# Moving one broadcast product from VectorE to GpSimd in the first layer of a spline graph network

## The diff under test

In the 12 base pairs VectorE still makes both masks, but writes `hi` to a buffer in SBUF of its own, and GpSimd makes the product behind its two `spread` operations of the same pair. The two blocks of the first pair (`OB - 2`, `OB - 1`) and the later rounds keep `spread_piece` on VectorE. The buffer `spread` is renamed `ov_spread`.

```diff
+        hi_ready = sem("hi_ready")
+        hi_sb = sb("hi1", [P, NT], F32, c)
...
                 dve.wait_ge(s_added, it + 1)
-                spread_piece(ch, it, 0, s_spread)
+                b = bass.ds(it, 1)
+                nc.vector.tensor_tensor(hot[:, 0, :], iota_ps, g["ov_lo"][:, b].to_broadcast([P, P]), ALU.is_equal)
+                nc.vector.tensor_tensor(hi_sb[:, :], iota[:, 0:NT], g["ov_hi"][:, b].to_broadcast([P, NT]), ALU.is_equal).then_inc(hi_ready, 1)
...
-            start, per = ch.n, HATS + 3
+            start, per = ch.n, HATS + 2
...
             with pool.Fori(0, PAIRS) as it:
                 for u in range(2):
                     spread(it + 2, base_c(it, u), u, u, TPB, of_block, NQ)
+                hold(pool, hi_ready, it + 1, held["pool"])
+                b = bass.ds(it, 1)
+                nc.gpsimd.tensor_tensor(ov_spread[:, 0], over[:, b, :].to_broadcast([P, NT, F]),
+                                        hi_sb[:, :].unsqueeze(2).to_broadcast([P, NT, F]), ALU.mult).then_inc(s_spread, 1)
```

More of the change, by code:

```diff
@@ L690, in first_layer @@
         ovn, ov_i = sb("ovn", [P, ROUNDS], F32, c), sb("ov_i", [P, ROUNDS], I32, c)
-        hot, spread = sb("ov_hot", [P, 2, P], F32, c), sb("ov_spread", [P, 2, NT, F], F32, c)
+        hot, ov_spread = sb("ov_hot", [P, 2, P], F32, c), sb("ov_spread", [P, 2, NT, F], F32, c)
         sum_ps = ps("sum_ps", [P, 2, 512], F32, c)
@@ L705, in first_layer @@
             "turned_copied1", "dve_c")]
-        mini_ready, mini_taken, rec_clear = sem("mini_ready"), sem("mini_taken"), sem("rec_clear")
+        mini_ready, mini_taken, rec_clear, hi_ready = sem("mini_ready"), sem("mini_taken"), sem("rec_clear"), sem("hi_ready")
+        hi_sb = sb("hi1", [P, NT], F32, c)
         dve_o, s_spread, s_added, s_spread_last, s_added_all, s_dve = [sem(n + "one") for n in (
@@ L840, in spread_piece @@
                 ch.need(t)
-                nc.vector.tensor_tensor(spread[:, v], over[:, b, :].to_broadcast([P, NT, F]),
+                nc.vector.tensor_tensor(ov_spread[:, v], over[:, b, :].to_broadcast([P, NT, F]),
                                         hi[:, v, :].unsqueeze(2).to_broadcast([P, NT, F]), ALU.mult).then_inc(done, 1)
@@ L984, in add_piece @@
                     last = nc.tensor.matmul(add_ps[:, b0 * F:b1 * F], hot[:, v, :],
-                                            spread[:, v, b0:b1, :].rearrange("p t f -> p (t f)"), start=first, stop=done is s_added_all)
+                                            ov_spread[:, v, b0:b1, :].rearrange("p t f -> p (t f)"), start=first, stop=done is s_added_all)
                 if some[-1] == banks[-1]:
```

## The program it belongs to

```python
def spline_conv(x, row, col, basis, idx, W, b):
    z = jnp.einsum('ni,kio->nko', x, W).reshape(N * K, Fout)
    gathered = z[col[:, None] * K + idx]
    msg = jnp.einsum('es,eso->eo', basis, gathered)
    out = jax.ops.segment_sum(msg, row, num_segments=N)
    deg = jax.ops.segment_sum(jnp.ones_like(msg[:, 0]), row, num_segments=N)
    return out / jnp.maximum(deg, 1.0)[:, None] + b
...
basis, idx = spline_basis(pseudo)               # degree 1, KS = 5, D = 3, S = 8 corners
h = jnp.ones((N, 1), x.dtype)
h = jax.nn.elu(spline_conv(h, row, col, basis, idx, stn1_w, stn1_b))    # first layer, 64 features
h = jax.nn.elu(spline_conv(h, row, col, basis, idx, stn2_w, stn2_b))
h = jax.nn.elu(h @ stn3_w + stn3_b)
t = h @ stn4_w + stn4_b
new_pseudo = jnp.clip(pseudo + t[col] - t[row], 0.0, 1.0)
basis2, idx2 = spline_basis(new_pseudo)
...
x = _layernorm(x + spline_conv(x, row, col, basis2, idx2, conv_w, conv_b), axis=-1)
```

## Where the time went without the edit

| | us |
|---|---|
| median of 3 runs | 2998.2 (2997.16 to 3000.08) |
| profiled execution, its own time | 3003.78 |
| span of its trace | 3002.0 |
| stretch of the product's instructions, first to last start | 1122.7 to 1216.0 |

### Its profile

The page is one execution under the profiler, slowest core; times in us unless marked ns, Lnnn a source line. Parts: engine busy times, 40 slices in busy tenths (PEclk is TensorE's granted clock), DMA queues, the critical chain, the costliest instruction groups (busy, mean ns, idle before and its releaser), DMA issues. The chain is left out here.

```text
span 3002.0 us, 71831 instructions
## 1 busy us (share of the span) xinstructions
PE 2061.8 (69%) x24833; PEld 1701.3 (57%) x24833; DVE 1872.9 (62%) x5327; ACT 1185.7 (39%) x1896; POOL 2063.1 (69%) x2099
## 2 busy tenths in 40 slices
PE   4666555555555037378787777777778877999997
PEld 4566555444555024256565566565566656888885
DVE  8888777667775138454544455445455448888885
ACT  3444333333343044232333322333223336666664
POOL 1777777777777753377777777777777727888872
PEclk7555555555555559789999999899998969999998
DMA  2000000000000020132222222222222213222221
GB/s 104 4 3 3 3 3 3 3 3 3 3 3 3 3 52 2 49 49 55 55 50 56 47 56 55 49 56 47 56 55 49 57 28 47 32 32 33 32 32 22
DMA packets 217166, 97.18 MB, mean 32 GB/s; under 512 B 194238, under 2 KB 197668, under 8 KB 216736
## 3 DMA queue, kind: packets, MB, share of 16 engines
q0 software_dynamic: 63904, 47.85, 9.5%
q1 hardware_dynamic: 152824, 44.10, 6.4%
q10 hardware_dynamic: 260, 2.56, 0.2%
HBM read 69.77 MB, written 24.97 MB: 32 GB/s over the span
## 5 line engine op out<-in xcount | busy, mean ns | idle before, releaser
L275 POOL DMA_INDIRECT slots<-record,slot_i x784 | 759.7, 969 | 305.5 <-issue 246.3
L1633 POOL DMA_INDIRECT feattwo<-table,index x800 | 757.8, 947 | 258.9 <-issue 239.1
L1523 PE MATMUL agg_pstwo<-aparttwo,basistwo 128*125 128x256 f32 x1600 | 442.6, 438 | 224.8 <-DVE aparttwo L1352 134.6
L1523 PEld LDWEIGHTS agg_pstwo<-aparttwo,basistwo 128*125 128x125 f32 x1600 | 341.5, 220 | 322.0 <-issue 258.1
L535 PE MATMUL lookup<-places,hot_t 128*128 128x75 f32 x1568 | 343.0, 407 | 109.4 <-ACT hot_t L601 109.4
L1352 DVE TENSOR_TENSOR aparttwo<-feattwo,factorstwo 128x1024 f32<-128x1024 f32 x200 | 243.4, 1217 | 266.0 <-DMA feattwo<-table,index 265.8
L535 PEld LDWEIGHTS lookup<-places,hot_t 128*128 128x128 f32 x1568 | 325.2, 314 | 131.6 <-issue 131.6
L1441 ACT COPY aggtwo<-agg_pstwo 125x1024 f32<-125x1024 f32 x200 | 202.4, 1012 | 489.3 <-PE agg_pstwo L1523 489.3
L1541 PE MATMUL rows_pstwo<-aggtwo,wttwo 125*64 125x64 f32 x9728 | 294.3, 222 | 53.3 <-ACT aggtwo L1447 18.6
L1541 PEld LDWEIGHTS rows_pstwo<-aggtwo,wttwo 125*64 125x64 f32 x9728 | 288.8, 138 | 70.4 <-issue 70.4
L526 PE MATMUL row_bc<-ident_h,col_labels 128*128 128x128 f16 x791 | 103.4, 307 | 260.7 <-ACT col_labels L574 260.6
(11 more groups left out here) (327 smaller groups left out, 3731.9 us busy)
## 6 DMA issues: line engine op xcount, KB each, us to landing
feattwo<-table,index POOLq DMA_INDIRECT x800, 2.5
x_slots<-x_part SPq DMA_DIRECT2D x25, 512.0 KB
apart<-x_slots SPq DMA_DIRECT2D x400, 32.0 KB
slots<-record,slot_i POOLq DMA_INDIRECT x784, 2.1
slots<-zeros SPq DMA_DIRECT2D x1, 5544.0 KB, 21.8
apart_o<-x_slots SPq DMA_DIRECT2D x208, 8.0 KB
extra<-t_nodes,t_index POOLq DMA_INDIRECT x192
rec<-slots SPq DMA_DIRECT2D x12, 224.0 KB, 2.5
```

The lines of the kernel that those rows point to most:

```text
L275: pool.indirect_dma_start(slots, bass.IndirectOffsetOnAxis(ap=slot_i[:, u, j:j + 1], axis=0), record[:, u, j, :], None).then_inc(sent[u], 16)
L1523: last = nc.tensor.matmul(agg_ps[:K, at, j * NQ * F:(j + 1) * NQ * F], basis[:, i % 2, j, :], apart[:, i % 2, j].rearrange("p q f -> p (q ...
L1633: pool.indirect_dma_start(feat[:, h.feat, j, :], None, table, bass.IndirectOffsetOnAxis(ap=index[:, h.feat, j:j + 1], axis=0)).then_inc(ca ...
```

## On the chip

Change in run time: +0.78%.

The changed kernel takes 3025.5 us (median of 4 runs, 3017.67 to 3028.18) against 2999.1 us for the kernel before beside it: a ratio of 1.0078 [1.0057, 1.0099], slower by about 23 us by the ratio (the medians lie 26.4 us apart). The forecast was 3008.5 us with a range up to 3018. The profiled execution was the shortest of the four, 3017.67 us with a span of 3015.9 us.

The account below looks back on a forecast made before the run. TensorE's order was taken to bound the base pairs: the product's branch grows 1.46 us, less 0.60 us of slack, 0.86 us a pair. Over 12 pairs 10.3 us on top of 2998.2 us gives 3008.5 us, range 3002.5 to 3018.

Parts of the forecast that it names:

- TensorE's order sets the pace of a pair: In the base pairs, TensorE's order was taken to set the pace, 7.73 us from one pair's masks to the next.
- the way through the product had only 0.60 us of slack behind ScalarE's copies: At the weighing: it starts at 1205.09, the product's branch ends at 1204.49, so 0.60 us of slack.
- The product's length on GpSimd: In each base pair: 1272 ns for 640 elements scaled to 1600, an estimated 3.18 us against 1.82 us on VectorE.
- GpSimd is free when the masks are made: In each base pair: GpSimd is free then, so the product starts about 0.1 us after the second mask.
- its next hats, behind the product, are ready for the next sums: In each base pair: GpSimd's own work of 5.7 us fits, and its next hats are still ready for the next sums.
- the two engines may slow each other: While VectorE makes the next hats beside GpSimd's product: named as a way to a worse time, with no size given.
- the sum: Per base pair: 3.18 - 1.82 + 0.1 = 1.46 us branch growth, less 0.60 us of slack, gives 0.86 us.
- a pair would take 0.86 us more: In each of 12 base pairs: 0.86 us longer, 10.3 us in all.
- The growth of the way: From the masks through the product to the addition's first half: the branch grows by 1.46 us.

## Looking back

### Why the prediction was wrong

The main cause of the measured loss: the longer product makes TensorE wait 1.7 to 2.3 us in each base pair behind the first, where it had been about 0.6, its granted clock falls (mean over 11 pairs 0.86 instead of 0.98), and the same 1599 matmuls take 78.1 us instead of 66.5. With three matmuls of no use put into each wait, and all else as changed, the granted clock stayed at 1.00 and the kernel took 3010.4 us, a ratio of 1.0033 to the kernel before, instead of 1.0078; that is about 0.45% or 13.5 us of some 23. With the product left on VectorE and only made 1.26 us longer, the clock fell as much (0.84) and the kernel lost as much (1.0074), so the clock's fall does not need the product on GpSimd. The rest of the loss, 0.33% or about 10 us, is what the longer way through the product costs at full clock, together with a late mask: the one-hot mask `hi`, which VectorE makes for the product, is held up beside GpSimd's work on the hats.

- That TensorE's order sets the pace of a pair and that the way through the product had only 0.60 us of slack behind ScalarE's copies: right in kind. Where the clock was at full and the mask not late, the pair went from 7.73 to 8.23 us for a way that was 1.18 us longer, so the slack was 0.68 us: the weighing starts 0.07 us ahead of the end of the addition's first half in the rows (1209.53 and 1209.60).
- The product's length on GpSimd, estimated at 3.18 us by scaling the 1272 ns of a 640-element operation there: measured 2.87 us. With the start 0.12 us later, the way from the masks to the first half of the addition grew from 2.49 to 3.67 us, by 1.18 and not 1.46 us. The GPSIMD Engine Reference of the Trainium skill (section 3, Performance versus the Vector engine) has 4497 ns for a `tensor_tensor` add of 2048 fp32 elements. An estimate scaled from that figure is 3.51 us for 1600; the trace doesn't bear it out for this broadcast product, as 2.87 us was measured.
- That GpSimd is free when the masks are made, and that its next hats, behind the product, are ready for the next sums: the second held, the first only in part. The next sums start 0.22 us after the masks begin, as before. But one of VectorE's first three operations on the next hats, 0.34 us before, stands for 2.9 to 3.0 us until the product is done, GpSimd's own hats wait for VectorE's, and they still run when the next mask `hi` is made, unless the pair was a slow one and they are done by then. That mask then takes 0.38 to 0.74 us instead of 0.18, and the product starts later. With the waits filled, so that the clock plays no part, the pair took 8.60 and not 8.23 us, and the product started 0.37 us later behind the masks; I put the 0.37 us down to this from the rows, as no run took it away by itself. That the two engines may slow each other was named as a risk, but had no term in the sum. In the changed kernel the late mask also lengthens TensorE's wait in four of the pairs, from 1.7 or 1.8 to 2.3 us, and the clock fell in each of these; how much of the clock's loss goes by this way stays open. The SBUF page of the Trainium skill (SBUF — State Buffer, Who interferes with whom) has the two engines share one port pair: `tensor_scalar` in a two-port mode contends for it, and so does a VectorE operation with two SBUF inputs beside a GpSimd operation that reads SBUF; the second to come is blocked until the first is done. The trace agrees: the held operations on the hats are `tensor_scalar` (in which mode, it does not tell), and the held mask has both inputs in SBUF.
- That a pair would take 0.86 us more: with the waits filled, at full clock, it was 0.87 us, but by luck. The growth of the way was put 0.28 us too high and the slack 0.08 us too low, and the 0.37 us of the late mask was left out. Over 12 pairs that is 10.4 us, against 10.3 us in the forecast.
- The step that failed: the sum took TensorE's durations from the rows of before, and so took for granted that they stay; it had no term for the clock. A pair's matmuls need 5.96 us at full clock and 7.6 to 8.9 us where it falls; keeping the clock up by matmuls in the waits gave back 12.0 of the 20.5 us by which the 11 pairs had grown. The trace of before showed the price in its first pair: the granted clock was 1.00 to the end of a wait of 2.43 us (1129.70 to 1132.10), and 0.54 behind it (1132.10 to 1135.80), where the first half of the addition took 3.65 us and not the 1.96 us of later pairs. The row of it:

```profile
1132.12 3.65 PE L984 MATMUL add_ps<-ov_spread,ov_hot 128*128 128x512 f32 x4 [2.43 <-DVE ov_spread L841]
```

### What to carry to other kernels

Here TensorE ran at full clock in a loop with short waits, and a longer wait cost twice: its own length, and the slower matmuls behind it. So price a longer branch at both clock levels, with durations of the same matmuls from a slow and a fast stretch of the trace; a single slow pair behind a long wait, as the first pair of the kernel before, is enough to read them from. Before an operation moves to GpSimd, look at what VectorE will do beside it: an operation that is held up there can make the next turn late even if VectorE had time to spare.

### What the runs showed of the hardware

With waits of 1.7 to 2.3 us in pairs of 8.2 to 11.7 us, the granted clock fell from full (1.00, the level of 2.4 GHz) to half (0.50, 1.2 GHz) within many of the pairs: the mean was 0.71 to 0.84 in those and 1.00 in others between them, with the same work in each. The length of the wait alone did not decide it: the clock fell in pairs with waits of 1.73 and 1.78 us and stayed at full in pairs with 1.68 and 1.79. Matmuls that compute nothing of use, put into the waits, kept it at 1.00 and brought back 0.45% of the kernel's time (a ratio of 1.0033 instead of 1.0078); in the kernel before, where the clock was at 0.98, they changed nothing (0.9998). A `tensor_scalar` of VectorE, 0.34 us by itself, took 2.98 us beside a GpSimd product of 2.87 us, and a mask of 128 x 25, 0.18 us by itself, took 0.73 us beside GpSimd's hats.
